# A selective state space layer and an MoE feed-forward on one core: the recurrence over 2048 columns, the state turned by TensorE, C as a scalar per token

## Chip, cores, metric

The kernel runs on 1 core of one Trainium2 chip. The metric is device time in microseconds of a whole execution, as the median of the runs shown.

## What is computed

Two layers over x of 4 sequences of 512 tokens with 512 features. The first is a selective state space layer with 512 channels and 16 states a channel, gated and added to x; the second is a mixture of experts (2 shared, 4 of 16 routed). The change is in the first. Per sequence:

```
u     = silu(conv4(in_proj(ctx)))                      # 512 channels x 512 tokens
B, C, dt = x_proj(u)                                   # 16 x 512, 16 x 512, 16 x 512
delta = softplus(dt_proj(dt) + dt_bias);  A = -exp(A_log)
for t:                                                 # for each channel and state n
    state = state * exp(delta_t * A) + delta_t * u_t * B_t[n]
    y_t   = sum_n state[n] * C_t[n]
y = (y + D * u) * silu(z);   x2 = x + y^T
```

z is the normalised x, read in the same memory order, with 512 channels by 512 places. The second layer works on the layer-normed x2.

## The kernel before

Memory has channels on the 128 partitions and tokens in the free dimension: 4 channel tiles `e` (ET = 4) of 512 tokens (L). `LC` = 4 is the number of 128-token tiles, `DS` = 16 the states, `NB` = 4 the sequences (called batches here), `b` the one at work. The stage is a chain of engines that count each other's steps with semaphores. The order on each engine is written out by hand: `scan(b, e)` runs over four groups `q` of four states `r`, the middle groups in hardware loops (`quads`).

For each pair of channel tile and state:

- ScalarE (`decay`, L771) writes exp(delta * A) into one of four PSUM banks `dA`; delta, u and du = delta * u lie in SBUF in `ring`, two halves for two batches.
- GpSimd (`scan`, L585) writes `dBu` = du * B in SBUF for two states at once (128x1024), from `Bb`, B broadcast to all partitions. Each waits for the scan that last read its half of `dBu`.
- VectorE (`recur`, L1220) runs the recurrence with tensor_tensor_scan over 512 columns, in place in the PSUM bank.
- VectorE (`weigh`, L1229) multiplies by the broadcast `Cb` into `hc`, in SBUF.
- TensorE (`add`, L1006) sums the 16 states with an identity product into a PSUM bank `yp`, which began with D * u (L999).

At a channel tile's end VectorE multiplies by silu(z) (`gated`, L1191). After a batch TensorE turns y (L962) and VectorE adds it to x (`add_x`, L1195). `bc_dram` carries B and C to memory and back, broadcast in four parts each.

Beside it on the same engines go the next batch's projections (L926, L936, L947), the three taps of its convolution on VectorE (`conv`, L1175, u and xin both in SBUF), its step sizes on GpSimd (`step_size`, L568 and L570, both inputs in SBUF) and on ScalarE, silu of u and z, and for the batch before the moments (L1147), the reciprocal root on GpSimd (`power`, L563), the normalised rows (`high` on ScalarE, `low` on VectorE, L1204, both inputs in SBUF), their turning (L975) and the gate (L987).

```
dve.tensor_tensor_scan(dA[r][:], dA[r][:], dBu[:, (r // 2) % 2, r % 2, :], 0.0, ALU.mult, ALU.add)
dve.tensor_tensor(hc[:, r, :], dA[r][:], Cf[:, bass.ds(q * (4 * L) + r * L, L)], ALU.mult)
pe.matmul(yp[n % 2][:], ident[:], hc[:, r, :], start=False, stop=False, skip_group_check=True)
pool.tensor_tensor(dBu[:, s, :, :], src, Bb[:, bass.ds(q * 4 + 2 * s, 2), :], ALU.mult)
```

Then come the experts: expert weights are split into two half-precision parts by ScalarE (L837, L842) and VectorE (`lo_up`, L1288), TensorE multiplies (L1061, L1076), GpSimd adds the results to the output by indirect DMA. The weights of the first block are loaded while the last batch is still in the recurrence; its first product waits for `lo_up`, and TensorE's first step there, `scan_over`, for all work of the recurrence.

## Time and profile before

| | us |
|---|---|
| median of 3 runs | 1362.57 (1362.3 to 1372.44) |
| the profiled execution | 1362.59 |
| its span | 1360.8 |
| VectorE busy | 1083.2 (80%) |
| TensorE matmul busy | 1149.0 (84%) |
| ScalarE busy | 727.8 (53%) |
| GpSimd busy | 715.8 (53%) |
| mean granted clock | 0.947 of full |

PE is TensorE's matmul, PEld its weight load, DVE is VectorE, ACT ScalarE, POOL GpSimd; a q behind a name is its sequencer, and SPq issues DMAs. Shares over the whole span mix the recurrence with the experts, so the stages are to be read one by one.

### The profile page before, as it was taken

What the parts mean: (1) busy time and instruction counts of PE and PEld (TensorE: products, weight loads), DVE (VectorE), ACT (ScalarE), POOL (GpSimd) and SP (SyncE); (2) the same over time, 40 slices, a digit from 0 to 9 for tenths busy, and PEclk for the clock granted to TensorE, in tenths of its full rate; (3) what the DMA queues carried; (4) which work ended last, traced back from release to release, by engine and by line L of the source; (5) the groups of instructions that cost most, each with busy time, mean ns of one, the idle gap of its engine ahead of it and who ended that gap; (6) DMA issues with size and microseconds to landing.
All of it is one profiled execution on the core that took longest, in us unless ns stands there. A gap on an engine that the chain in (4) does not pass through costs nothing.

```text
span 1360.8 us, 22645 instructions
## 1 busy us (share of the span) xinstructions
PE 1149.0 (84%) x7363; PEld 708.0 (52%) x7363; DVE 1083.2 (80%) x1678; ACT 727.8 (53%) x1204; POOL 715.8 (53%) x383
## 2 busy tenths in 40 slices
PE   6767676776678667669899799999999999999995
PEld 2212122322232123247677578778777787777774
DVE  3889998999999999974787626677678878887873
ACT  5444644555445544353122225666667777777772
POOL 1656674566546866611235425556555555465543
PEclk8889988989798999999999899999999999999998
DMA  4500330124010502043336327889989999999993
GB/s 139 224 18 0 145 118 25 70 83 172 23 65 31 224 31 103 0 134 76 57 63 169 52 47 202 254 243 261 256 238 299 288 301 299 300 296 295 308 288 49
DMA packets 56571, 212.61 MB, mean 156 GB/s; under 512 B 7731, under 2 KB 7859, under 8 KB 45507
## 3 DMA queue, kind: packets, MB, share of 16 engines
q1 hardware_dynamic: 33920, 160.53, 33.6%
q0 software_dynamic: 22304, 49.82, 18.7%
q10 hardware_dynamic: 288, 1.57, 0.3%
q8 instruction: 28, 0.46, 0.1%
q14 instruction: 31, 0.23, 0.1%
HBM read 173.62 MB, written 38.27 MB: 156 GB/s over the span
## 4 chain that ended last, share of the span: by engine, by line
PE 46%; DVE 27%; issue 12%; ACT 6%; DMA 5%; DVEq 2%; POOL 1%; ACTq 0%; SPq 0%; POOLq 0%
PE pu L1061 26%; DVE dA L1220 13%; PE py L1076 11%; DVE hc L1229 4%; PE yp L1006 4%; DMA Cb<-bc_dram 3%; DVE ring L1175 2%; PE tp L1085 2%; DVE up_hl L1288 1%; DMA out<-yb,meta 1%; DVE stat L1147 1%; ACT xT L863 1%; DVE in_tile L1495 1%; PE pp L936 1%; DVE a L1305 1%
## 5 line engine op out<-in xcount | busy, mean ns | idle before, releaser
L1061 PE MATMUL pu<-xT,up_hl 128*128 128x256 f16 (+3 forms) x4608 | 455.3, 260 | 22.2 <-ACT xT L863 11.2
L1061 PEld LDWEIGHTS pu<-xT,up_hl 128*128 128x128 f16 (+1 forms) x4608 | 415.0, 107 | 74.1 <-issue 37.1
L1006 PE MATMUL yp<-hc,ident 128*128 128x512 f32 x512 | 310.8, 707 | 156.9 <-DVE hc L1229 156.6
L659 POOL DMA_INDIRECT out<-yb,meta x111 | 235.4, 2120 | 363.7 <-DVE yb L1318 222.0
L585 POOL TENSOR_TENSOR dBu<-ring,Bb 128x1024 f32<-128x1024 f32 x128 | 301.0, 2353 | 187.6 <-DVE dA L1220 179.5
L1220 DVE TENSOR_TENSOR_SCAN dA<-dA,dBu 128x512 f32<-128x512 f32 x256 | 310.2, 1217 | 33.9 <-ACT dA L771 17.8
L1006 PEld LDWEIGHTS yp<-hc,ident 128*128 128x128 f32 x512 | 86.3, 206 | 364.5 <-DVE hc L1229 352.4
L771 ACT ACTIVATE dA<-ring,negA 128x512 f32<-128x512 f32 x256 | 171.7, 686 | 152.7 <-DVE hc L1229 152.3
L1076 PE MATMUL py<-dn_hl,a_hl 128*128 128x512 f16 (+1 forms) x999 | 226.2, 379 | 0.0
L1288 DVE SCALAR_TENSOR_TENSOR up_hl<-up_raw,up_hl 128x704 f16<-128x704 f32 x200 | 176.7, 884 | 14.4 <-ACT up_hl L837 14.1
L1229 DVE TENSOR_TENSOR hc<-dA,Cb 128x512 f32<-128x512 f32 x256 | 170.8, 672 | 0.0
L837 ACT ACTIVATE up_hl<-up_raw 128x704 f16<-128x704 f32 x200 | 155.1, 778 | 7.4 <-DVE yv L1191 7.4
L850 ACT ACTIVATE sg<-pu 128x256 f32<-128x256 f32 (+2 forms) x192 | 66.6, 347 | 154.5 <-PE pu L1061 154.3
L1076 PEld LDWEIGHTS py<-dn_hl,a_hl 128*128 128x128 f16 (+1 forms) x999 | 95.0, 97 | 103.8
L856 ACT ACTIVATE a_hl<-a 128x256 f16<-128x256 f32 (+2 forms) x192 | 74.0, 385 | 125.0 <-DVE a L1305 124.2
L648 POOL DMA_INDIRECT xg<-rows_dram,tok_of x79 | 127.8, 1617 | 24.1 <-issue 24.1
L1318 DVE TENSOR_SCALAR yb<-py,meta 128x512 f32<-128x512 f32 x111 | 82.6, 748 | 56.2 <-PE py L1076 55.8
L1305 DVE SCALAR_TENSOR_TENSOR a<-pu,sg 128x256 f32<-128x256 f32 (+2 forms) x192 | 73.4, 382 | 59.9 <-ACT sg L850 57.9
L1311 DVE TENSOR_TENSOR a_hl<-a,a_hl 128x256 f16<-128x256 f32 (+2 forms) x192 | 73.3, 382 | 23.9 <-ACT a_hl L856 23.9
L863 ACT ACTIVATE xT<-tp 128x1024 f16<-128x1024 f16 x95 | 91.7, 1006 | 1.0 <-PE tp L1085 1.0
L1295 DVE SCALAR_TENSOR_TENSOR dn_hl<-dn_raw,dn_hl 128x1024 f16<-128x1024 f32 x50 | 62.1, 1241 | 36.4 <-ACT dn_hl L844 36.4
L842 ACT ACTIVATE dn_hl<-dn_raw 128x1024 f16<-128x1024 f32 x50 | 52.8, 1057 | 28.9 <-PE py L1076 27.1
(174 smaller groups left out, 756.9 us busy)
## 6 DMA issues: line engine op xcount, KB each, us to landing
up_raw<-in_upT SPq DMA_DIRECT2D x50, 1408.0 KB, 7.6
dn_raw<-in_downA SPq DMA_DIRECT2D x50, 512.0 KB, 5.4
Bb<-bc_dram SPq DMA_DIRECT2D x16, 1024.0 KB, 4.7
Cb<-bc_dram SPq DMA_DIRECT2D x16, 1024.0 KB, 5.9
dn_raw<-in_downB SPq DMA_DIRECT2D x50, 192.0 KB, 7.1
out<-xs SPq DMA_DIRECT2D x16, 256.0 KB, 2.0
rows_dram<-row SPq DMA_DIRECT2D x16, 256.0 KB, 2.0
xg<-rows_dram SPq DMA_DIRECT2D x8, 512.0 KB, 3.9
```

The lines of the kernel that those rows point to most:

```text
L585: pool.tensor_tensor(dBu[:, s, :, :], src, Bb[:, bass.ds(q * 4 + 2 * s, 2), :], ALU.mult).then_inc(dbu_ready, 1)
L648: pool.indirect_dma_start(out=xg[b.s][:, t, :].bitcast(U32), out_offset=None, in_=rows_dram[:, :], in_offset=bass.IndirectOffsetOnAxis(ap= ...
L659: pool.indirect_dma_start(out=out[:, :], out_offset=bass.IndirectOffsetOnAxis(ap=meta[:, b.m + t, 1:2], axis=0), in_=yb[:, b.s, t, :], in_ ...
L771: act.activation(dA[r][:], delta[:, b % 2, e, :], ACT.Exp, scale=negA[:, bass.ds(q * 4 + (e * DS + r), 1)]).then_inc(dA_ready, 1)
L837: act.activation(up_hl[:, b.s, 0, k, :], up_raw[b.s][:, k, :], ACT.Copy, scale=WS).then_inc(up_hi, 1)
L863: act.activation(xT[:, b.x, :, t * P:(t + 1) * P], tp[t][:], ACT.Copy).then_inc(xT_ready, 1)
L1006: pe.matmul(yp[n % 2][:], ident[:], hc[:, r, :], start=False, stop=False, skip_group_check=True).then_inc(sum_done, 1)
L1061: mm = pe.matmul(pu[c][0:m, half * TB:half * TB + b.w], up_hl[:, b.s, w, k, half * I + at:half * I + at + m], xT[:, b.x, v * KT + k, 0:b.w ...
L1076: mm = pe.matmul(py[t][:], a_hl[0:m, b.s, v, c, t * P:(t + 1) * P], dn_hl[0:m, b.s, w, c, :], start=(j == 0), stop=(j == len(steps) - 1))
L1220: dve.tensor_tensor_scan(dA[r][:], dA[r][:], dBu[:, (r // 2) % 2, r % 2, :], 0.0, ALU.mult, ALU.add).then_inc(scan_done, 1)
L1229: dve.tensor_tensor(hc[:, r, :], dA[r][:], Cf[:, bass.ds(q * (4 * L) + r * L, L)], ALU.mult).then_inc(hc_ready, 1)
L1288: dve.scalar_tensor_tensor(out=up_hl[:, b.s, 1, k, :], in0=up_raw[b.s][:, k, :], scalar=WS, in1=up_hl[:, b.s, 0, k, :], op0=ALU.mult, op1= ...
```

## The change

The loops are exchanged: the state `s` is outside, and one step `g = 16 b + s` takes all four channel tiles at once.

- ScalarE writes exp(delta * A) of four tiles into `dA`, now in SBUF with two halves. Column 0 of tiles 1 to 3 is zeroed once, and the exponential leaves it out, so one scan over 2048 columns starts afresh at each tile.
- GpSimd writes `dBu` for 2048 columns in one instruction, with B of one state repeated over four tiles.
- VectorE makes one scan over 2048 columns, from `dA` and `dBu` into `h`, all three in SBUF with two halves.
- TensorE turns the state: 16 transposes of 128x128 (`turn_h`) into four PSUM banks `hT`, one for each 128-token tile, with tokens on the partitions. C is then a scalar of each partition (`CT`, from a product of its own, `c_turned`).
- Token tiles 0 and 1 (TS = 2): ScalarE copies scaled by C into `hs` (`scale`), TensorE adds them up in PSUM (`add`, banks `yT`). Token tiles 2 and 3: VectorE multiplies by C and adds to `acc` in SBUF (`weigh`).
- silu(z) is turned by TensorE and copied by ScalarE (`szT`); `finish` gates and adds to x for the whole batch with eight VectorE instructions. y is no longer turned.
- C's broadcast, its buffer and its transfers go; `bc_dram` becomes `b_dram`. D * u comes from products with u as weights (`skip`).
- The taps of the convolution keep their sum in a PSUM bank until the last. Batch 0's step sizes move to VectorE, those of batches 1 to 3 stay on GpSimd, at states 12 to 14 of the batch before.
- The hardware loops of this stage become straight code. The experts stay the same but for the order of their first waits: TensorE's first step also waits for the complete x2.

```diff
-        dA = [pb(f"dA{i}") for i in range(4)]
-        yp = [pb(f"yp{i}") for i in range(2)]
+        dA = sb("dA", [P, 2, ET, L])
+        dBu = sb("dBu", [P, 2, ET, L])
+        h = sb("h", [P, 2, ET, L])
+        hT[1], yT[1], hT[2], hT[3], yT[0], hT[0] = [pb(n) for n in ("hT1", "yT1", "hT2", "hT3", "yT0", "hT0")]
...
@@ gpsimd
+            def step(b, s):
+                g = DS * b + s
+                if s % 4 == 0:
+                    pool.wait_ge(b_ready, 16 * (4 * b + s // 4 + 1))
+                if s == 0:
+                    pool.wait_ge(du_ready, 4 * b + ET)
+                wait(pool, scan_done, per_step(g - 2))
+                pool.tensor_tensor(dBu[:, g % 2], du[:, b % 2], Bb[:, s:s + 1, :].to_broadcast([P, ET, L]),
+                                   ALU.mult).then_inc(dbu_ready, 1)
+            def beside(b, s):
+                if b and s == 2:
+                    power(2 * b)
+                if b + 1 < NB:
+                    if s == 12:
+                        step_size(b + 1, 0)
+                    if s == 13:
+                        power(2 * b + 1)
+                        step_size(b + 1, 1)
+                    if s == 14:
+                        step_size(b + 1, 2)
+                        step_size(b + 1, 3)
+            for g in range(NB * DS):
+                if g + 1 < NB * DS:
+                    step(*divmod(g + 1, DS))
+                beside(*divmod(g, DS))
@@ scalar
+                if e == 0:
+                    wait(act, scan_done, per_step(g - 2))
+                lo = 1 if e else 0
+                act.activation(dA[:, g % 2, e, lo:], delta[:, b % 2, e, lo:], ACT.Exp,
+                               scale=negA[:, e * DS + s:e * DS + s + 1]).then_inc(dA_ready, 1)
...
+            def scale(g, c):
+                act.wait_ge(h_turned, LC * g + c + 1)
+                wait(act, sum_done, k + 1 - TS)
+                act.activation(hs[:, c, :], hT[c][:], ACT.Copy,
+                               scale=CT[:, b % 2, c, s:s + 1]).then_inc(hs_ready, 1)
...
+            for g in range(NB * DS):
+                if g + 1 < NB * DS:
+                    for e in range(ET):
+                        decay(g + 1, e)
+                beside(*divmod(g, DS))
+                for c in range(TS):
+                    scale(g, c)
@@ tensor
+                for e in range(ET):
+                    mm = pe.transpose(hT[c][:, e * P:(e + 1) * P], h[:, g % 2, e, c * P:(c + 1) * P], ident[:])
+                mm.then_inc(h_turned, 1)
...
+                pe.wait_ge(hs_ready, k + 1)
+                pe.matmul(yT[c][:], ident[:], hs[:, c, :], start=False, stop=(s == DS - 1),
+                          skip_group_check=True).then_inc(sum_done, 1)
@@ vector
+            def recur(g):
+                dve.wait_ge(dbu_ready, per_step(g))
+                dve.wait_ge(dA_ready, ET * (g + 1))
+                wait(dve, h_turned, LC * (g - 1))
+                flat = lambda a: a[:, g % 2].rearrange("p e l -> p (e l)")
+                dve.tensor_tensor_scan(flat(h), flat(dA), flat(dBu), 0.0, ALU.mult, ALU.add).then_inc(scan_done, 1)
...
+                sums = acc[:, b % 2, c - TS, :]
+                dve.scalar_tensor_tensor(out=sums if s < DS - 1 else hT[c][:], in0=hT[c][:],
+                                         scalar=CT[:, b % 2, c, s:s + 1], in1=sums,
+                                         op0=ALU.mult, op1=ALU.add).then_inc(weighed, 1)
...
+                for c in list(range(TS, LC)) + list(range(TS)):
+                    dve.tensor_tensor(bank[c][:], bank[c][:], szT[:, c, :], ALU.mult).then_inc(gated_ok, 1)
+                for c in range(LC):
+                    dve.tensor_tensor(xs[:, b % 2, c, :], bank[c][:], xs[:, b % 2, c, :], ALU.add).then_inc(x2_ready, 1)
...
+            def beside(b, s):
+                if b:
+                    if s == 0:
+                        finish(b - 1)
+                    if s == 1:
+                        moments(b - 1)
+                    if s == 2:
+                        norm_scale(2 * b)
+                    if 5 <= s <= 8:
+                        low(b - 1, s - 5)
+                    if s == 9:
+                        keep_logits(b - 1, pp[0])
+                if b + 1 < NB:
+                    if 1 <= s <= 4:
+                        conv(b + 1, s - 1)
+                    if s == 12:
+                        moments(b + 1)
+                    if s == 13:
+                        norm_scale(2 * b + 1)
...
+            for g in range(1, NB * DS):
+                recur(g)
+                for c in range(TS, LC):
+                    weigh(g - 1, c)
+                beside(*divmod(g, DS))
```

`per_step(g)` is g + 4 (the first step counts four times, as it runs tile by tile).

## Rows read from the trace of the kernel before

**Rows 1.** Stages: length, busy time and count of each engine, clock, DMA share, GB/s
```profile
0.00:37.70 37.70, 26.64 (x37) 8.72 (x38) 12.79 (x28) 23.37 (x34) 7.26 (x14) 0.79 0.38 133
37.70:584.10 546.40, 390.07 (x824) 130.86 (x822) 525.31 (x649) 264.99 (x376) 341.33 (x163) 0.91 0.22 82
584.10:1360.80 776.70, 732.26 (x6504) 568.44 (x6503) 545.06 (x1002) 439.43 (x795) 367.17 (x207) 0.98 0.75 209
```
**Rows 2.** Groups of 37.7 to 584.1 us: busy us, mean ns, idle before and its releaser
```profile
L1220 DVE TENSOR_TENSOR_SCAN dA<-dA,dBu 128x512 f32<-128x512 f32 x256 | 310.2, 1217 | 33.9 <-ACT dA L771 17.8 <-POOL dBu L585 15.9
L585 POOL TENSOR_TENSOR dBu<-ring,Bb 128x1024 f32<-128x1024 f32 x127 | 298.7, 2353 | 185.4 <-DVE dA L1220 179.5 <-DMA Bb<-bc_dram 5.8
L771 ACT ACTIVATE dA<-ring,negA 128x512 f32<-128x512 f32 x255 | 171.0, 686 | 152.7 <-DVE hc L1229 152.3
L1229 DVE TENSOR_TENSOR hc<-dA,Cb 128x512 f32<-128x512 f32 x255 | 170.2, 672 | 0.0
...
L568 POOL TENSOR_TENSOR ring<-ring (+1 forms) x15 | 19.0, 1269 | 0.0
...
L711 ACT ACTIVATE sz<-xs,nmr,rstd 128x512 f32<-128x512 f32 x12 | 8.8, 802 | 0.0
...
L563 POOL TENSOR_TENSOR rstd<-veps,powexp 128x4 f32<-128x4 f32 x6 | 6.1, 1014 | 13.1 <-DVE veps L1152 13.1
```
**Rows 3.** Timeline in batch 3, VectorE and TensorE: start, duration
```profile
577.73 1.21 DVE L1220 TENSOR_TENSOR_SCAN dA<-dA,dBu 128x512 f32<-128x512 f32 x1
577.86 1.13 PE L1006 MATMUL yp<-hc,ident 128*128 128x512 f32 x2 [0.59 <-DVE hc L1229]
578.86 0.67 DVE L1229 TENSOR_TENSOR hc<-dA,Cb 128x512 f32<-128x512 f32 x1
579.45 1.21 DVE L1220 TENSOR_TENSOR_SCAN dA<-dA,dBu 128x512 f32<-128x512 f32 x1
```
**Rows 4.** Timeline: two VectorE instructions with both inputs in SBUF, and GpSimd
```profile
190.36 2.35 POOL L585 TENSOR_TENSOR dBu<-ring,Bb 128x1024 f32<-128x1024 f32 x1
191.42 1.84 DVE L1175 SCALAR_TENSOR_TENSOR ring<-xin,taps,ring 128x512 f32 x1
...
255.03 2.35 POOL L585 TENSOR_TENSOR dBu<-ring,Bb 128x1024 f32<-128x1024 f32 x1 [1.00 <-DVE dA L1220]
256.05 1.89 DVE L1204 TENSOR_TENSOR row<-xn,row 128x512 f16<-128x512 f32 x1
```
**Rows 5.** Single lines, whole span: durations in ns, least, median, most
```profile
L1204 DVE TENSOR_TENSOR row<-xn,row x16: 676/693/1895, 231.5 to 612.4; 128x512 f16<-128x512 f32 x16
L1175 DVE SCALAR_TENSOR_TENSOR ring<-xin,taps,ring x48: 745/752/2674, 12.7 to 358.8; 128x512 f32<-128x512 f32 x30, 128x512 f32 x18
L585 POOL TENSOR_TENSOR dBu<-ring,Bb x128: 2337/2352/2367, 35.2 to 577.3; 128x1024 f32<-128x1024 f32 x128
```
**Rows 6.** Timeline: scan, dBu after it, instructions of other kinds beside dBu
```profile
183.94 1.23 DVE L1220 TENSOR_TENSOR_SCAN dA<-dA,dBu 128x512 f32<-128x512 f32 x1
185.37 2.35 POOL L585 TENSOR_TENSOR dBu<-ring,Bb 128x1024 f32<-128x1024 f32 x1 [3.46 <-DVE dA L1220]
187.38 0.68 DVE L1195 TENSOR_TENSOR xs<-pp,xs 128x512 f32<-128x512 f32 x1
192.52 0.60 PE L962 MATMUL pp<-ident,yv 128*128 128x128 f32 x4
...
141.46 2.37 POOL L585 TENSOR_TENSOR dBu<-ring,Bb 128x1024 f32<-128x1024 f32 x1 [1.02 <-DVE dA L1220]
142.47 2.46 DVE L1147 BATCH_NORM_STATS2 stat<-xs 128x6 f32<-128x512 f32 x4
```
**Rows 7.** Scans of the routing, both inputs in SBUF, 256 and 16 columns
```profile
L1426 DVE TENSOR_TENSOR_SCAN cum_t<-keep,count x1: 692/692/692, 674.4 to 674.4; 128x256 f32<-128x256 f32 x1
L1439 DVE TENSOR_TENSOR_SCAN small_to<-ones,small_e x1: 192/192/192, 677.4 to 677.4; 128x16 f32<-128x16 f32 x1
```
**Rows 8.** Groups of 200 to 330 us: a table load
```profile
L711 ACT ACT_TABLE_LOAD x1 | 1.3, 1283 | 0.0
```
**Rows 9.** Timeline of the start: ScalarE's three tiles, first dBu
```profile
35.08 1.49 ACT L730 ACTIVATE ring<-ring 128x1536 f32<-128x1536 f32 x1
35.25 2.35 POOL L585 TENSOR_TENSOR dBu<-ring,Bb 128x1024 f32<-128x1024 f32 x1 [2.17 <-DMA Bb<-bc_dram]
```
**Rows 10.** Timeline of the recurrence's end
```profile
582.88 1.21 DVE L1220 TENSOR_TENSOR_SCAN dA<-dA,dBu 128x512 f32<-128x512 f32 x1
592.39 0.68 DVE L1195 TENSOR_TENSOR xs<-pp,xs 128x512 f32<-128x512 f32 x1
593.00 0.88 DVE L1288 SCALAR_TENSOR_TENSOR up_hl<-up_raw,up_hl 128x704 f16<-128x704 f32 x1
593.93 8.03 PE L1061 MATMUL pu<-xT,up_hl 128*128 128x256 f16 x72 [2.05 <-DVE up_hl L1288]
596.29 0.38 DVE L1150 BATCH_NORM_AGGREGATE mv<-stat 128x2 f32<-128x6 f32 x4
596.71 0.17 DVE L1152 TENSOR_SCALAR veps<-mv 128x4 f32<-128x4 f32 x1
```

More of the change, by code:

```diff
@@ L18 @@
 NB = 4
+TS = 2
 L = 512
@@ L1093, in turn @@
                 down(cur)
-            for c in range(LC):
-                turn_y(NB - 1, c, 2)
             scan_over(pe)
             pe.wait_ge(ident16_ok, 2)
+            pe.wait_ge(x2_ready, NT)
             turn_xg(blk(0))
@@ L1333, in turn @@
                 weigh_y(cur)
-            gated(4 * NB - 1)
+            for c in range(TS, LC):
+                weigh(NB * DS - 1, c)
+            finish(NB - 1)
             for c in range(LC):
-                add_x(NB - 1, c, 2)
                 lo_up(blk(0), c)
```

693 lines of the change are left out of this document (333 added, 360 removed).

## Prediction

> **What bounds the kernel now.** Begin with the table of stages [rows 1]. The recurrence runs from 37.7 to 584.1 us; in it VectorE is busy for 525.3 of 546.4 us and nothing else comes near. From 584.1 us on TensorE bounds the experts (732.3 of 776.7 us), and the change does not touch them. Then the groups of the recurrence stage [rows 2]: VectorE's 256 scans (310.2 us) and 256 products with C (170.2 us) are its bulk, and GpSimd's 128 products dBu are busy for 298.7 us beside them. ScalarE, TensorE and GpSimd have long idle times there, mostly put down to VectorE. The steady timeline [rows 3] gives the pace: a scan is recorded with 1.21 us but the product starts 1.13 us after it, the next scan 0.59 us after that. So 1.72 us for one state of one channel tile, 6.9 us for one state of all four tiles, 440 us for the 256 pairs; the rest of the 546 us is side work on the same engine. Per state of four tiles the stage now costs 546.4/64 = 8.54 us.
>
> The view that decides this case is that of GpSimd beside VectorE [rows 4 to 6]. A VectorE instruction with both inputs in SBUF does not run while a GpSimd product runs. `low` normally takes 0.68 us; the one issued at 256.05 us, with dBu running from 255.03 to 257.38, ends at 257.94: 0.56 us after GpSimd, just what 512 columns need. A tap of `conv` issued at 191.42 beside dBu (190.36 to 192.71) ends at 193.26, 0.55 us after it, against 0.75 undisturbed. It made no progress before that. Instructions with one input in PSUM or with one input only pass untouched beside the same dBu: `add_x` takes 0.68 us at 187.38, four bn_stats 2.46 us at 142.47 [rows 6]. GpSimd's own durations hold within 1% (2337 to 2367 ns) [rows 5], so it is VectorE that waits. Now dA is in PSUM, so neither the scan nor the product with C has two SBUF inputs; only taps and `low` pay.
>
> **The change, part by part.** *The scan.* Four scans of 512 become one of 2048. Scans of 16, 256 and 512 columns took 0.19, 0.69 and 1.22 us [rows 2, 7]: 2.08 ns a column and 0.16 fixed. That gives 4.43 us for 2048 (4.35 to the next start), against 4 x 1.13 now: nothing gained or lost in VectorE's own time, some 0.2 us a state. But the scan now reads dA and dBu, both in SBUF.
>
> *The product with C.* Four VectorE products (4 x 0.59 us) become two `scalar_tensor_tensor` of 512 columns on a PSUM source, some 0.67 us apart (a tap takes 0.75 us, the spacing is 0.08 less, as with the scan), so 1.35 us; the other two tokens' tiles go over ScalarE and TensorE. By VectorE's time alone a state falls from 6.9 to 4.35 + 1.35 = 5.7 us. One input is in PSUM, so these run beside GpSimd.
>
> *GpSimd.* dBu for 2048 columns: 512 take 1.27 us and 1024 take 2.35 us [rows 2, 5], so 2.12 ns a column and 0.18 fixed: 4.52 us (upper bound two of today's, 4.70). It waits for scan g-2, and starts 0.20 us after a scan ends (scan to 185.16, dBu from 185.37) [rows 6]. `step_size` stays on it for three batches, 24 x 1.27 = 30.5 us, and the power six times, 6 x 1.01 = 6.1 us [rows 2].
>
> *How the two meet.* If scan g-1 ends at T, dBu of g+1 is released at once and starts at T+0.20. VectorE first has its two products of the state before (to T+1.35) and then issues scan g, which finds GpSimd at work until T+4.72. The scan then needs 2048 x 2.08 = 4.27, plus 0.02 as seen in [rows 4]: it ends at T+9.01. The next dBu was waiting for exactly that end. So a state costs 0.20 + 4.52 + 4.29 = 9.01 us, and each engine waits for the other although both buffers are double. Issue order cannot break this, as there are always two products between scans on VectorE and none between dBus on GpSimd.
>
> The Trainium skill, "SBUF — State Buffer", section "Who interferes with whom", states that a DVE instruction with two SBUF inputs contends with a GpSimd instruction that reads SBUF and that the second to issue blocks fully; the trace agrees for `scalar_tensor_tensor` and `tensor_tensor` [rows 4, 6], and has no scan of this kind beside GpSimd. By that rule the sum is the one below; if the scan were exempt it would be the first rival. The page makes the lock hold in the other direction too, which no row of this trace shows; here it would cost nothing, as GpSimd waits for the scan's end anyway.
>
> *What hides in those 9 us.* VectorE has 4.72 - 1.35 = 3.4 us free a state. Three taps (2.3 us, now on PSUM, so their waits for GpSimd go) and moments of the next batch (2.46 + 0.4 + 0.2, with gaps 3.2 [rows 10]) fit. Two places do not: `finish` (8 x 0.61 = 5.0) overruns by 1.6 us in three batches, and moments with a tap group in one state (5.5) by 2.1 us in two: 9.0 us. `low` reads two SBUF tiles: it waits for GpSimd and delays the scan by its 0.58 us, 12 times: 7.0 us. ScalarE has per state four exponentials (about 0.64 apart [rows 2]) and two scaled copies, which I take at the 0.69 us of an exponential (bounds 0.59 to 0.81, plain copy and `high`): 3.9 us; its worst side work, silu_z (4 x 0.75) with two table loads (2 x 1.28) and a copy (6.2 us in all) [rows 2, 8], makes 10.1, but dA has a whole scan of slack (from the end of scan g to the start of scan g+2, 13.7 us). TensorE has 16 transposes (4 in 0.60 us [rows 6]) and two identity products (1.12 us recorded for a pair of passes [rows 3]): 4.6 us. Both are hidden. Of the new waits, `norm_scale` stands on VectorE's queue behind a power that GpSimd runs after its dBu, so at T+1.2 of the next period at worst, while VectorE is in its products; and TensorE's turning of tiles 2 and 3 waits in a batch's first state for `finish` (to T+6.4), where the scan that reuses that half of h comes at T+13.7. Both 0. If the cover of ScalarE were gone, its overrun would cost 4 us twice a batch. The 16 broadcasts of C and 16 MB of traffic go, but nothing waited for them: worth 0. Straight code in place of loops: 0, as no wait in the stage is put down to a sequencer; up to 5 us either way.
>
> *Start.* dBu waits for B as now, landed at 35.25 us [rows 9]. From there to the end of scan 2, what excludes each other is: dBu 4 x 1.27 and 3 x 4.52, batch 0's step sizes on VectorE 6 x 0.55, scans 4 x 1.13 and 2 x 4.3, together 35.1 us; with 1 us for waiting on ScalarE's exponential and logarithm of three tiles (1.5 us each) the third scan ends at about 71 us.
>
> *Sum.* 71 + 61 x 9.01 (549.6) + step sizes 30.5 + 12 handovers between their halves at 0.2 (2.4) + powers 6.1 + `low` 7.0 + overruns 9.0 = 675.6 us for the end of the last scan, against 584.1 now [rows 1, 10]: +91.5. The step sizes count in full, since one of the two engines always holds the port.
>
> *Tail.* Now the last scan ends at 584.1 and the residual is complete at 593.1, with three lo_up in between, the first expert product at 593.9 [rows 10]. Afterwards: transposes and last products to 3.5 us after the scan, eight instructions of `finish` to 8.3, four lo_up (4 x 0.82) to 11.6, against 9.8 now: +1.8 us. The profiled execution took 1362.59 us for a span of 1360.8, equal to the median (1362.57). 1362.6 + 91.5 + 1.8 = **1456 us**.
>
> Bounds of this case. Down: a handover of 0 and the scan's fixed part wholly hidden, -12 us; half of the power and step sizes hidden, -18. Up: dBu at 4.70, +11; a handover of 0.4, +12; ScalarE's overruns uncovered, +12. So 1426 to 1491.
>
> **The rivals.** *The scan is not blocked* (other side). It uses each input only every second cycle, so it could do without what GpSimd holds; the mechanism lies in the scan alone and decides if it progresses beside dBu at over half its rate. Then VectorE bounds: the first state is done at 44.5 (ScalarE's logarithm at 38.7, then three tiles' step sizes and scans at 1.9 each), 63 x 5.7 = 359, side work in three batches (finish 15, moments 19, taps 28, `low` 7, rest 1) 70, and ScalarE's two blocks of table loads a batch beyond the 2.3 us of slack, 18: the last scan ends at 492, 92 earlier, so 1362.6 - 92 + 1.8 = 1272 us (1255 to 1300). For it: only that no row shows such a scan blocked. Against: both other instruction kinds are blocked without any progress, one of them (`low`) with plain operands.
>
> *The scan shares*: it runs at half rate beside dBu. From T+1.35 to T+4.72 it does 1.7 us of its 4.3, a state takes 7.3 us, 61 of them 104 us less: 1352 us, no measurable change.
>
> *Something worse than alternation*: the software side of GpSimd starts later after long scans, or the port passes back and forth between step sizes and scans with gaps. With 0.7 us more a state it is 1499 us; the constant 0.2 us of handover speaks against.
>
> **How the numbers follow.** Alternation 0.81, of it nine tenths in 1426 to 1491; not blocked 0.14; sharing 0.03; worse 0.02. The likeliest gives 1456. The range 1405 to 1495 takes in nearly all of the first case (0.79) and a little of its neighbours. A difference under 1% is about what a measurement here cannot tell from none. Faster by over 1%: 0.14; within: 0.03; slower by over 1%: 0.83.
>
> **What would show it.** In the changed profile: (1) scans of 128x2048 recorded with some 7.6 us (issued at T+1.35, ended at T+9.0) rather than 4.43, each ending 4.3 us after the end of a dBu; (2) dBu near 4.5 us, starting 0.2 us after a scan; (3) a period of 9.0 us in quiet states, and longer ones in the last states of batches 0 to 2, where the step sizes are; (4) the recurrence ends near 676 us; (5) after it the stage keeps its 777 us within a few; (6) ScalarE and TensorE under 60% busy in the recurrence. Scans of 4.43 us that overlap dBu would prove me wrong in the main step.

## The result, and the profile after

| | us |
|---|---|
| median before, 4 runs | 1362.87 (1362.3 to 1372.44) |
| median after, 4 runs | 1451.75 (1449.39 to 1454.66) |
| ratio, 95% interval | 1.0636 (1.0585 to 1.0686) |
| profiled execution after, its span | 1451.03, 1449.0 |

The change costs 6.4%. The forecast was 1456 us with a range of 1405 to 1495, so it came out 4 us high. The first view is the table of stages of the changed kernel from its first scan of 2048 columns on (length, then busy time and count of PE, PEld, DVE, ACT, POOL, granted clock, DMA share, GB/s); it answers to [rows 1].

```profile
52.20:664.60 612.40, 414.68 (x1772) 283.90 (x1772) 571.16 (x324) 341.49 (x525) 373.68 (x92) 0.80 0.11 41
664.60:1449.00 784.40, 734.93 (x6503) 570.26 (x6503) 548.56 (x1007) 441.37 (x797) 368.38 (x207) 0.97 0.74 207
```

The last scan ends at 664.6 us instead of 584.1 (+80.5), and what follows it takes 784.4 us instead of 776.7 (+7.7): together the +88.2 us of the span. VectorE shows 571 us busy in 612, which looks like an engine at its limit. The groups of that stretch, beside [rows 2], say what the busy time is made of.

```profile
L1255 DVE TENSOR_TENSOR_SCAN h<-dA,dBu 128x2048 f32<-128x2048 f32 x63 | 367.0, 5825 | 33.9 <-POOL dBu L573 33.9
L573 POOL TENSOR_TENSOR dBu<-ring,Bb 128x2048 f32<-128x2048 f32 x62 | 285.0, 4600 | 228.1 <-DVE h L1255 222.2 <-DMA Bb<-b_dram 4.4 <-DVE h L1260 1.2
...
L1241 DVE TENSOR_TENSOR row<-xn,row 128x512 f16<-128x512 f32 x12 | 47.6, 3963 | 0.0
...
L555 POOL TENSOR_TENSOR rstd<-veps,powexp 128x4 f32<-128x4 f32 x6 | 22.3, 3712 | 0.6
```

A mean over unlike instructions misleads, so look at least, median and most (ns) of single lines:

```profile
L1255 DVE TENSOR_TENSOR_SCAN h<-dA,dBu x63: 4393/5450/8701, 52.2 to 660.2; 128x2048 f32<-128x2048 f32 x63
L573 POOL TENSOR_TENSOR dBu<-ring,Bb x63: 4482/4538/8556, 45.8 to 650.1; 128x2048 f32<-128x2048 f32 x63
L1241 DVE TENSOR_TENSOR row<-xn,row x16: 681/3947/4014, 258.0 to 696.8; 128x512 f16<-128x512 f32 x16
L1212 DVE SCALAR_TENSOR_TENSOR nmr<-mv,rstd x8: 157/858/4110, 14.9 to 680.1; 128x4 f32<-128x4 f32 x8
L1197 DVE TENSOR_SCALAR veps<-mv x8: 170/526/2826, 11.6 to 678.8; 128x4 f32<-128x4 f32 x8
```

A scan takes 4.39 us at its shortest (4.43 by the prediction's fit) and up to 8.70; `low` takes 0.68 or 3.95. The excess is waiting that the records count as busy. Where it comes from is seen in the timeline of a quiet part of batch 0, that is, of states without side work (start, duration; VectorE's rows, then GpSimd's), the counterpart of [rows 3, 6]:

```profile
133.39 7.66 DVE L1255 TENSOR_TENSOR_SCAN h<-dA,dBu 128x2048 f32<-128x2048 f32 x1
140.97 1.38 DVE L1273 SCALAR_TENSOR_TENSOR acc<-hT,CT,acc 128x512 f32<-128x512 f32 x2
142.27 7.72 DVE L1255 TENSOR_TENSOR_SCAN h<-dA,dBu 128x2048 f32<-128x2048 f32 x1
...
141.19 4.51 POOL L573 TENSOR_TENSOR dBu<-ring,Bb 128x2048 f32<-128x2048 f32 x1 [4.43 <-DVE h L1255]
150.07 4.53 POOL L573 TENSOR_TENSOR dBu<-ring,Bb 128x2048 f32<-128x2048 f32 x1 [4.36 <-DVE h L1255]
```

The scan issued at 142.27 ends at 149.99, 4.29 us after the dBu that ended at 145.70: its whole length lies behind GpSimd's end. The next dBu starts 0.08 us later. Their records overlap, but the scan gets nothing done while dBu runs, and the period is 0.08 + 4.54 + 4.29 = 8.91 us. Below, "the lock" is short for this: a VectorE instruction with two SBUF inputs stands still while a GpSimd instruction that reads SBUF runs, and the other way round. Another place shows it with `low` (rows of 256 to 266 us): it, too, waits for dBu, and the scan behind it is free to run at once in its short form.

```profile
256.84 4.54 POOL L573 TENSOR_TENSOR dBu<-ring,Bb 128x2048 f32<-128x2048 f32 x1 [4.36 <-DVE h L1255]
257.99 3.94 DVE L1241 TENSOR_TENSOR row<-xn,row 128x512 f16<-128x512 f32 x1
261.85 4.41 DVE L1255 TENSOR_TENSOR_SCAN h<-dA,dBu 128x2048 f32<-128x2048 f32 x1
```

The lock holds the other way as well. A step size of GpSimd, 1.27 us when alone, issued while a scan runs (182.16 to 187.63):

```profile
182.16 5.47 DVE L1255 TENSOR_TENSOR_SCAN h<-dA,dBu 128x2048 f32<-128x2048 f32 x1 [4.29 <-POOL dBu L573]
...
183.43 5.27 POOL L563 TENSOR_TENSOR ring<-ring 128x512 f32<-128x512 f32 x1
```

**The ledger of the recurrence.** The end of each scan less the end of the one before gives a period for each state. Scan 2 ends at 69.70 us, the last at 664.57; the 61 periods between are, in us:

```
batch 0, states 3 to 15: 8.96 8.91 8.91 8.90 8.98 8.89 8.91 8.89 8.94 8.90 11.27 6.41 11.06
batch 1, states 0 to 15: 17.03 10.75 12.25 11.29 8.91 8.90 9.50 9.57 9.50 9.51 8.89 8.96 8.91 11.28 6.41 11.06
batch 2, states 0 to 15: 17.03 10.75 11.22 11.27 8.91 8.92 9.51 9.57 9.51 9.51 8.89 8.94 8.90 11.28 6.41 11.05
batch 3, states 0 to 15: 17.04 10.75 8.99 9.66 8.91 8.90 9.51 9.57 9.50 9.51 8.91 8.96 8.91 8.91 8.89 5.63
```

That is 61 x 8.91 = 543.5 us and 51.4 us above it: 3 x 10.1 around the step sizes (states 13 to 0), 3 x 1.84 behind `finish` (state 1), 3.3 + 2.3 + 0.1 behind moments and taps (state 2), 2.4 + 2.4 + 0.8 behind power and norm_scale (state 3), 3 x 2.45 for `low` (6 to 9), less 3.3 in the last period, beside which no dBu runs.

**Behind the recurrence**: the first 20 us as one row of the table of stages after the change, two rows of TensorE's timeline in them, and the row of the same 20 us before it.

```profile
664.60:684.60 20.00, 14.04 (x94) 10.94 (x95) 15.24 (x29) 11.17 (x16) 4.02 (x17) 0.74 0.56 188
```

```profile
672.98 1.86 PE L1131 MATMUL tp<-ident,xg 128*128 128x128 f16 x16 [4.67 <-DVE xs L1289]
676.12 10.20 PE L1107 MATMUL pu<-xT,up_hl 128*128 128x256 f16 x72 [1.27 <-ACT xT L876]
```

```profile
584.10:604.10 20.00, 13.79 (x113) 11.02 (x112) 13.37 (x28) 11.94 (x19) 4.02 (x17) 1.00 0.58 188
```

Before, the first 72 expert products began 9.8 us after the last scan and took 8.03 us [rows 10] at a granted clock of 1.00, the level of 2.4 GHz. Now they begin 11.5 us after it and take 10.20 us, in a stretch granted 0.74, so partly at 1.2 GHz; TensorE had idled 4.67 us ahead of the turning (672.98) and 1.27 us ahead of the products. That idle time is the change's own order of waits: before, TensorE turned the first expert input at 590.83, 2.2 us ahead of the complete residual (593.07), in 1.06 us; now it does so at 672.98, 0.25 us behind it (672.73), in 1.86 us. For the start of the products it is worth only some 0.2 us, as the last lo_up ends at 675.94. Of the 7.7 us 1.7 are the later start and 2.2 the slower first group; the scan `cum_t` of the routing is 4.4 us late (94.7 us behind the last recurrence scan, 90.3 before), and the other 3.3 us come later in the stage, in no one place that I could name.

The row of TensorE's turning in the kernel before:

```profile
590.83 1.06 PE L1085 MATMUL tp<-ident,xg 128*128 128x128 f16 x16
```

### The profile page after: what moved, and what is told of

Same layout as the page of the kernel before. It is cut to its first block, busy times and chain, and to the rows that moved or that the text cites. A ratio compares the mean times of both kernels' runs of the same rounds, so it can differ in the third digit from the quotient of the medians.

```text
span 1449.0 us, 23477 instructions
## 1 busy us (share of the span) xinstructions
PE 1182.7 (82%) x8355; PEld 871.6 (60%) x8355; DVE 1149.6 (79%) x1369; ACT 812.7 (56%) x1366; POOL 756.5 (52%) x315
## 4 chain that ended last, share of the span: by engine, by line
PE 35%; DMA 10%; DVE 7%; issue 5%; ACT 3%; POOL 2%; DVEq 0%; ACTq 0%; POOLq 0%
PE pu L1107 22%; PE py L1122 10%; DMA out<-yb,meta 8%; DVE h L1255 4%; PE tp L1131 2%; POOL out L652 2%; DMA xg<-rows_dram,tok_of 1%; ACT dA L768 1%; PE hT L1041 1%; PE pr L1170 1%; DVE in_tile L1541 1%; ACT up_hl L850 1%; ACT xT L876 1%; DVE yb L1363 0%; DVE up_hl L1333 0%
## 5 line engine op out<-in xcount | busy, mean ns | idle before, releaser
L573 POOL TENSOR_TENSOR dBu<-ring,Bb 128x2048 f32<-128x2048 f32 x63 | 290.4, 4613 | 228.1 <-DVE h L1255 222.2
L1255 DVE TENSOR_TENSOR_SCAN h<-dA,dBu 128x2048 f32<-128x2048 f32 x63 | 367.0, 5825 | 33.9 <-POOL dBu L573 33.9
L1041 PE MATMUL hT<-ident,h 128*128 128x128 f32 x1024 | 177.6, 345 | 173.2 <-DVE h L1255 154.2
L1041 PEld LDWEIGHTS hT<-ident,h 128*128 128x128 f32 x1024 | 158.5, 182 | 201.6 <-DVE h L1255 178.8
L778 ACT ACTIVATE hs<-hT,CT 128x512 f32<-128x512 f32 x128 | 84.1, 686 | 162.7 <-PE hT L1041 162.4
L1052 PE MATMUL yT<-hs,ident 128*128 128x512 f32 x256 | 150.7, 717 | 26.9 <-ACT hs L778 26.8
L768 ACT ACTIVATE dA<-ring,negA 128x511 f32<-128x511 f32 (+1 forms) x256 | 163.8, 715 | 15.5 <-POOL ring L560 12.6
L641 POOL DMA_INDIRECT xg<-rows_dram,tok_of x79 | 130.8, 1656 | 24.1 <-issue 23.8
L1052 PEld LDWEIGHTS yT<-hs,ident 128*128 128x128 f32 x256 | 55.7, 243 | 71.9 <-ACT hs L778 38.6
```

The source lines that it names most:

```text
L573: pool.tensor_tensor(dBu[:, g % 2], du[:, b % 2], Bb[:, s:s + 1, :].to_broadcast([P, ET, L]), ALU.mult).then_inc(dbu_ready, 1)
L641: pool.indirect_dma_start(out=xg[b.s][:, t, :].bitcast(U32), out_offset=None, in_=rows_dram[:, :], in_offset=bass.IndirectOffsetOnAxis(ap= ...
L768: act.activation(dA[:, g % 2, e, lo:], delta[:, b % 2, e, lo:], ACT.Exp, scale=negA[:, e * DS + s:e * DS + s + 1]).then_inc(dA_ready, 1)
L1041: mm = pe.transpose(hT[c][:, e * P:(e + 1) * P], h[:, g % 2, e, c * P:(c + 1) * P], ident[:])
L1052: pe.matmul(yT[c][:], ident[:], hs[:, c, :], start=False, stop=(s == DS - 1), skip_group_check=True).then_inc(sum_done, 1)
L1255: dve.tensor_tensor_scan(flat(h), flat(dA), flat(dBu), 0.0, ALU.mult, ALU.add).then_inc(scan_done, 1)
```

## Experiments

All ratios are to the kernel before on the same chip. The runs come from several chips, so a difference of a few us between two medians says little; the ends of scans and the periods, each from one profiled execution, say more. The diffs are to the changed kernel unless said otherwise, and show only the lines that matter.

### 1. GpSimd only writes

This leaves the product du * B out: dBu is a constant, so this GpSimd instruction reads no SBUF, and the output is not the layer's.

```diff
-                pool.tensor_tensor(dBu[:, g % 2], du[:, b % 2], Bb[:, s:s + 1, :].to_broadcast([P, ET, L]),
-                                   ALU.mult).then_inc(dbu_ready, 1)
+                pool.memset(dBu[:, g % 2], 0.001).then_inc(dbu_ready, 1)
```

> The changed kernel, but from state 1 on GpSimd only writes a constant (0.001) into dBu for 2048 columns in place of the product; so the recurrence has a constant input and the output is not the layer's. GpSimd's instruction then reads no SBUF; everything else, the two-input scan and all waits between the engines too, stays. Theory (the scan is held out by what GpSimd reads through): no scan is held beside a dBu; quiet states go from 8.91 us to 4.33 + 1.30 = 5.6 us, scans are recorded with 4.41 us, only those beside a step size or the power are longer; the recurrence ends near 490 to 510 us in place of 664.6, the time near 1290. If any GpSimd instruction holds the scan out, reading or not, a state costs the writing (some 1.8 us, from 0.52 us for 512 columns) plus 4.28, so 6.2 us, and scans are recorded longer than 4.4; about 530 us and 1320. If the scan is slow for another reason (the chain over ScalarE and TensorE), the period stays 8.9 and the time 1450.

Measured: 1304.14 us (1302.98 to 1305.3), ratio 0.957 (0.9542 to 0.9599). Scans by line, and a piece of timeline:

```profile
L1254 DVE TENSOR_TENSOR_SCAN h<-dA,dBu x63: 4390/4416/5475, 48.0 to 513.4; 128x2048 f32<-128x2048 f32 x63
```

```profile
453.42 1.81 POOL L573 MEMSET dBu<- 128x2048 f32 x1 [3.83 <-DVE h L1254]
454.58 4.41 DVE L1254 TENSOR_TENSOR_SCAN h<-dA,dBu 128x2048 f32<-128x2048 f32 x1
```

The scan is issued while the memset still runs (to 455.23) and takes its 4.41 us all the same; held to the memset's end it would have taken some 0.5 us more. So it is not only that GpSimd's instruction is shorter. The median scan is 4.42 against 5.45, the quiet period 5.63 against 8.91. So in quiet states VectorE, ScalarE and TensorE can keep the 5.7 us that the prediction gives them, and GpSimd's reading is what holds the scans. The few scans of up to 5.48 us stand beside step sizes, which still read SBUF. The last scan ends at 517.9 us where I expected 490 to 510, and the time is 14 us above the 1290 expected; that was not followed up. The Trainium skill, "SBUF — State Buffer", section "Who interferes with whom", lets a VectorE instruction with two SBUF inputs contend only with a GpSimd instruction that reads SBUF; the memset agrees.

### 2. More work for VectorE

```diff
+                wait(dve, extra, k - 1)
+                dve.bn_stats(spare[:, c - TS, :], Ddiag[:].rearrange("p e l -> p (e l)")).then_inc(extra, 1)
                 dve.scalar_tensor_tensor(out=sums if s < DS - 1 else hT[c][:], in0=hT[c][:],
```

> The changed kernel with two more VectorE instructions in each state, bn_stats over 512 columns of a constant (one SBUF input, 0.61 us apart, results unused): 126 of them, 77 us of VectorE work more. Theory (the port bounds, VectorE has 3.3 us free in a quiet state): quiet states stay at 8.9 us; only the states already filled (finish, moments with a tap group, those of the step sizes in which the scan is not held) grow by up to 1.2 us, about 20 of 63, so +10 to +25 us. Rival (VectorE's own busy time bounds): +1.2 us in every state, +77 us, quiet period 10.1 us.

Measured: 1461.02 us (1460.76 to 1461.29), ratio 1.0722 (1.0691 to 1.0753). The added group and a quiet state:

```profile
L1276 DVE BATCH_NORM_STATS2 spare<-Ddiag 128x6 f32<-128x512 f32 x128 | 85.8, 670 | 0.0
```

```profile
132.63 0.66 DVE L1276 BATCH_NORM_STATS2 spare<-Ddiag 128x6 f32<-128x512 f32 x1
132.79 4.54 POOL L575 TENSOR_TENSOR dBu<-ring,Bb 128x2048 f32<-128x2048 f32 x1 [4.36 <-DVE h L1257]
135.12 6.49 DVE L1257 TENSOR_TENSOR_SCAN h<-dA,dBu 128x2048 f32<-128x2048 f32 x1
```

85.8 us of work moved the last scan by 7.9 us (10 to 25 expected; 77 if VectorE's work were the bound). In quiet states the scan's record shrinks from 7.7 to 6.5 us and the period stays at 8.9: the work fits into the time in which VectorE was waiting. It costs mainly where the state was full already (state 1 goes from 10.75 to 11.94). VectorE's 571 busy microseconds are no bound; the alternation is.

### 3 and 4. dBu on VectorE, wholly and three tiles of four

```diff
+                dve.tensor_tensor(dBu[:, g % 2, 0:3], du[:, b % 2, 0:3],
+                                  Bb[:, s:s + 1, :].to_broadcast([P, 3, L]), ALU.mult).then_inc(dbu_mine, 1)
...
-                pool.tensor_tensor(dBu[:, g % 2], du[:, b % 2], Bb[:, s:s + 1, :].to_broadcast([P, ET, L]),
-                                   ALU.mult).then_inc(dbu_ready, 1)
+                pool.tensor_tensor(dBu[:, g % 2, 3:], du[:, b % 2, 3:],
+                                   Bb[:, s:s + 1, :].to_broadcast([P, 1, L]), ALU.mult).then_inc(dbu_ready, 1)
```

(Experiment 3 has all four tiles on VectorE and none on GpSimd.)

> The changed kernel with dBu of states 1 on computed by VectorE itself, in one instruction of 2048 columns ahead of the scan; GpSimd keeps the step sizes and powers. Theory: the 4.6 us of GpSimd leave the alternation and 2.2 us of VectorE come in, with nothing hidden any more: 4.33 + 1.30 + 2.2 = 7.8 us in a quiet state, with all of VectorE's side work (about 70 us) now beside nothing: the recurrence ends near 615 us, the time near 1402. The same work on the engine that was already the busiest makes it faster. Rival (VectorE's busy time bounds the changed kernel): +2.2 us a state, 139 us slower, 1590.

> As the run before it, but GpSimd computes the fourth channel tile of dBu (512 columns, 1.27 us), which fits into the 1.3 us in which VectorE multiplies by C with a PSUM input, and VectorE the other three (1.65 us). Theory: 4.33 + 1.30 + 1.65 = 7.3 us a quiet state, 0.5 us less than with all of it on VectorE, 33 us in all: about 1370, near the kernel before. If GpSimd's short product still catches the port ahead of the scan or of VectorE's product, up to 1.3 us a state more, 1400 to 1450.

Measured: 3: 1425.01 us (1422.65 to 1427.38), ratio 1.0457 (1.0411 to 1.0504). 4: 1397.5 us (1395.24 to 1399.76), ratio 1.0256 (1.021 to 1.0301). A state of experiment 4:

```profile
96.49 1.38 DVE L1287 SCALAR_TENSOR_TENSOR acc<-hT,CT,acc 128x512 f32<-128x512 f32 x2
...
96.65 1.27 POOL L576 TENSOR_TENSOR dBu<-ring,Bb 128x512 f32<-128x512 f32 x1 [8.45 <-DVE h L1259]
97.79 1.75 DVE L1268 TENSOR_TENSOR dBu<-ring,Bb 128x1536 f32<-128x1536 f32 x1
99.62 4.43 DVE L1259 TENSOR_TENSOR_SCAN h<-dA,dBu 128x2048 f32<-128x2048 f32 x1
```

Both beat the changed kernel: 2048 columns of dBu cost 2.28 us on VectorE and 4.54 on GpSimd, and under a lock it is the sum of both engines that counts. In 4, GpSimd's 1.27 us lie beside the products with PSUM inputs, but for the last 0.05 us. Quiet periods are 8.01 and 7.49 us where I expected 7.8 and 7.3: in the rows the scan starts 0.08 us after the end of the product that it needs, where two VectorE instructions that don't depend on each other start some 0.07 us ahead of the other's end. Both lose to the kernel before, since scan, dBu and products together are more VectorE time than its 6.9 us a state. The times came out 23 and 27 us above what I expected. In experiment 3 the last scan ends at 633.9 us, not near 615: 0.2 us in each of 61 states is 13 of these 19 us, and the side work costs 79 us above the quiet period where I had some 70, while scan 2 ends 3 us earlier than in the changed kernel. For experiment 4 it was not taken apart.

### 5. dA in PSUM, scans by tile

With dA in PSUM a scan has one SBUF input, as before the change. It takes two banks, so the turned state has to do with two others, each used twice a state.

```diff
-        dA = sb("dA", [P, 2, ET, L])
+        dA = [hT[3], hT[1]]
+        turned = [hT[0], hT[0], hT[2], hT[2]]
...
+                dve.tensor_tensor_scan(h[:, g % 2, e, :], dA[e % 2][:], dBu[:, g % 2, e, :], 0.0,
+                                       ALU.mult, ALU.add).then_inc(scan_done, 1)
```

> A repair of the changed kernel that computes the same: the scan reads dA from PSUM again. Two of the four banks hT go to it: token tiles 0 and 1 are turned into one bank one after the other, tiles 2 and 3 into another; the scan goes tile by tile (512 columns) over two PSUM banks, in the order scan, scan, product, scan, scan, product on VectorE; ScalarE is at most two exponentials ahead; the last state's sums stay in acc. States stay outside, GpSimd's product of 2048 columns and everything on C stay. Theory (the port): no scan is held by dBu, all are recorded near 1.21 us; a quiet state costs 4 x 1.13 + 1.30 = 5.8 to 5.9 us in place of 8.91; with VectorE's side work of about 22 us a batch and stalls on ScalarE's table loads, now covered by two banks only, the recurrence ends near 520 to 540 us; time 1320 (1300 to 1350), clearly below both kernels. If ScalarE's short lead or TensorE's one bank for two tiles bounds instead, quiet states cost 7 us or more and the time is 1370 to 1420. If the port was not the cause, about 1450.

Measured: 1484.53 us (1482.13 to 1488.9), ratio 1.0885 (1.0845 to 1.0925): the largest miss, 165 us off. Scans by line, and two rows of the table of waits from 50 to 697 us (engine, tile, line, released by; us, times, longest):

```profile
L1260 DVE TENSOR_TENSOR_SCAN h<-dA,dBu x252: 1189/1202/1225, 49.7 to 695.6; 128x512 f32<-128x512 f32 x126
```

```profile
DVE acc L1279 <- PE hT L1044: 147.1, 58, 7.4
...
PE yT L1055 <- ACT hs L780: 120.0, 51, 5.4
```

No scan is held: the longest takes 1.225 us. The lock is gone from them, as expected, and the time is worse, because a chain took its place: a bank is turned, read by ScalarE or VectorE, and only then turned again, and TensorE's side work stood between the turns. VectorE waited 147 us for the turned state. That the order is to blame, and not the lock, is tested by experiment 8. The run also says that the four banks of the change were not spare.

### 6. Step sizes on VectorE in every batch

> The changed kernel with the step sizes of batches 1 to 3 on VectorE, in states 13 (tile 0) and 14 (tiles 1 to 3) of the batch before, as batch 0 already has them; same output. Theory: 24 x 1.27 = 30.5 us leave what alternates, 24 x 0.6 = 14.4 us of two-input VectorE work come in: 16 us faster, 1436. If the price of the step sizes had been hidden (as the rival with VectorE as the bound has it), it is 14 us slower, 1466.

```diff
-                    if s == 12:
-                        step_size(b + 1, 0)
...
+                    if s == 14:
+                        for e in range(1, ET):
+                            step_size(e, b + 1)
```

Measured: 1439.34 us (1439.04 to 1439.65), ratio 1.0543 (1.0503 to 1.0583). The last scan ends 9.3 us earlier, at 655.3; states 13 to 0 cost 7.0 us above the quiet period in place of 10.1, three times. 16 us were expected, 1436 in all. Part of what is missing is `norm_scale` again, which now stands ahead of the first step size: issued at 169.07, it took 4.10 us, to the end of a dBu at 173.15. Still the shorter instruction on the other engine wins, although VectorE is the one that looks full.

### 7. norm_scale behind the taps

> The changed kernel with VectorE's taps ahead of norm_scale in the third state of a batch; same output. norm_scale reads two small SBUF tiles and was recorded with 3.50 us instead of 0.16 beside a dBu, with 2.2 us of taps behind it. Theory: the taps now run while dBu does, norm_scale waits where nothing is behind it but the scan, and the two states concerned go from 11.3 us to about 9.1: 4 us faster in all, 1448, at the edge of what a time can show; the periods of these states decide. Rival (the 11.3 us are due to the power on GpSimd, 1.0 us, and late input for the taps): periods stay above 10.5.

```diff
                 if b:
-                    if s == 2:
-                        norm_scale(2 * b)
...
                     if 1 <= s <= 4:
                         conv(b + 1, s - 1)
+                if b and s == 2:
+                    norm_scale(2 * b)
```

The changed kernel first, then the experiment, at the same state of batch 2:

```profile
389.49 4.53 POOL L573 TENSOR_TENSOR dBu<-ring,Bb 128x2048 f32<-128x2048 f32 x1 [5.61 <-DVE h L1255]
390.56 3.48 DVE L1212 SCALAR_TENSOR_TENSOR nmr<-mv,rstd 128x4 f32<-128x4 f32 x1
393.97 1.53 DVE L1220 SCALAR_TENSOR_TENSOR pp<-xin,taps,pp 128x512 f32<-128x512 f32 x2
...
396.20 4.42 DVE L1255 TENSOR_TENSOR_SCAN h<-dA,dBu 128x2048 f32<-128x2048 f32 x1
```

```profile
389.91 1.25 DVE L1212 SCALAR_TENSOR_TENSOR nmr<-mv,rstd 128x4 f32<-128x4 f32 x1
391.08 4.41 DVE L1255 TENSOR_TENSOR_SCAN h<-dA,dBu 128x2048 f32<-128x2048 f32 x1
```

Four columns (0.16 us alone) took 3.48 us, to GpSimd's end at 394.02, and pushed three taps behind the lock. With the taps ahead, the period of that state falls from 11.3 to 9.04 and 9.03 us in batches 1 and 2, as expected, and the last scan ends 5.1 us earlier (659.5). The median, 1447.91 us (1444.72 to 1451.09), ratio 1.0606 (1.0555 to 1.0657), shows 3.8 us of it; its two runs are too few to tell that from no change, so the evidence is in the periods. They also answer the rival of the expectation (above 10.5).

### 8 to 10. From the PSUM version to one that is faster

Each builds on the one before it, from experiment 5 on. Experiment 8 changes TensorE's order:

```diff
                 turn_h(g, 0)
                 turn_h(g, 2)
+                beside(*divmod(g, DS))
                 turn_h(g, 1)
                 add(g, 0)
-                add(g, 1)
-                beside(*divmod(g, DS))
                 turn_h(g, 3)
+                add(g, 1)
```

> The repair again, computing the same, with only TensorE's order changed: its side work comes right after the turning of tiles 0 and 2, and tile 3 is turned ahead of the second sum, instead of both coming last. In the run before, no scan was held (two scans in 2.33 us), but VectorE waited 143 us for turned tiles: the turning of tile 3, on which the last product of a state waits, stood behind TensorE's second sum and side work, these behind ScalarE's second copy, and that behind the exponential for the scan after next. Theory (that chain, made by my order, hid the gain from the freed port): a quiet state falls to 6 us, the recurrence ends near 530, 1330 (1300 to 1360). Rival (the two shared banks by themselves make a chain as long as the held port's period): quiet states stay over 8 us, 1430 or more.

Measured: 1398.11 us (1392.38 to 1399.38), ratio 1.0249 (1.0222 to 1.0276). It is 86 us less than in 5, so the chain was the cause there, and quiet states take 5.8 us, as expected. But 1330 us were expected, 68 less: states with side work take 8 to 12.7, and the lock had only moved to what still has two SBUF inputs:

```profile
251.87 4.54 POOL L578 TENSOR_TENSOR dBu<-ring,Bb 128x2048 f32<-128x2048 f32 x1 [5.76 <-DVE h L1260]
252.36 4.59 DVE L1246 TENSOR_TENSOR row<-xn,row 128x512 f16<-128x512 f32 x1
```

```profile
L1246 DVE TENSOR_TENSOR row<-xn,row x16: 679/4584/4658, 231.1 to 645.0; 128x512 f16<-128x512 f32 x16
```

`low` now stands right behind the last scan, which is what releases dBu, so it waits 3.9 us each time with all scans behind it. Before the change it had been issued 1.0 us into a dBu of two states, half as long [rows 4]. Experiment 9 puts VectorE's side work between the third and the fourth scan, where dBu can't be running yet:

```diff
+                recur(g, 0)
+                recur(g, 1)
+                weigh(g - 1, 2)
+                recur(g, 2)
                 beside(*divmod(g, DS))
+                recur(g, 3)
+                weigh(g - 1, 3)
```

> The second repair, computing the same, with one shift on VectorE: its side work of a state (all but finish) stands between the third and the fourth scan of 512 columns, in place of behind the last product. In the run before, dBu starts when a state's last scan ends, and the side work right behind it met it: low took 4.60 us instead of 0.68 (12 times), norm_scale 3.75 instead of 0.15 (6 times), the last bit of the moments 1.17 instead of 0.17 (6 times): 75 us in all. By the third scan dBu (4.53 us) is over, and the next cannot start before the fourth. Theory (the port, now against the small instructions): these are recorded near 0.7, 0.2 and 0.2 us; 75 us go, of which some turn into waits for ScalarE, whose lead stays short: 1335 (1320 to 1355), faster than both kernels. Rival (the states of 8 to 12 us are due to ScalarE's two-bank lead and only shown at these instructions): the time stays at 1385 to 1400 with new waits at the scans.

Measured: 1356.34 us over 8 runs (1351.98 to 1363.62), ratio 0.9945 (0.992 to 0.9969). That is 42 us less than in 8, but 21 above the 1335 expected and just outside the range given.

```profile
L1246 DVE TENSOR_TENSOR row<-xn,row x16: 664/668/693, 231.6 to 602.4; 128x512 f16<-128x512 f32 x16
```

```profile
L1225 DVE SCALAR_TENSOR_TENSOR pp<-xin,taps,pp 128x512 f32<-128x512 f32 x24 | 18.1, 755 | 16.9 <-ACT pp L692 16.5
```

`low` is never held now. What is left is that VectorE waits 16.5 us for ScalarE ahead of the taps, as they now come earlier in the state than their input. Experiment 10 puts the taps (one SBUF input, the other in PSUM, so by the lock a dBu beside them should not hold them) behind the last product:

```diff
-                    if 1 <= s <= 4:
-                        conv(b + 1, s - 1)
...
+                if g // DS + 1 < NB and 1 <= g % DS <= 4:
+                    conv(g // DS + 1, g % DS - 1)
```

> The third repair with the three taps of a state back behind its last product, the rest of the side work still between the third and fourth scan; same output. In the run before, the small two-input instructions were no longer held (low 0.67 us), but VectorE waited 16.5 us for the taps' input, as these now came earlier than ScalarE's copy. The taps read one SBUF tile and one PSUM bank, so by the theory they need no place free of dBu. Theory: the 16.5 us go, partly into ScalarE's lead: 1345 (1338 to 1352), 1 to 2% under the kernel before. Rival (ScalarE's exponentials wait for the scans either way and the taps only covered that): 1354 to 1358, no change.

Measured: 1331.45 us over 5 runs (1330.26 to 1337.09) against 1363.67 for the kernel before, ratio 0.9771 (0.9746 to 0.9796): 2.3% under the kernel before and 8% under the changed one. The forecast was 1345 (1338 to 1352), so the gain is larger than I could account for: the last scan ends 25.9 us earlier than in 9 (543.9, not 569.8), of which the waits explain 16.5. The taps run beside dBu now and take 0.74 to 0.76 us each, so they are not held. Scans by line, and `low` between the third and the fourth scan with dBu only behind them:

```profile
L1260 DVE TENSOR_TENSOR_SCAN h<-dA,dBu x252: 1187/1209/1224, 49.6 to 542.7; 128x512 f32<-128x512 f32 x126
```

```profile
501.58 0.67 DVE L1246 TENSOR_TENSOR row<-xn,row 128x512 f16<-128x512 f32 x1
502.16 1.21 DVE L1260 TENSOR_TENSOR_SCAN h<-dA,dBu 128x512 f32<-128x512 f32 x1
...
503.45 4.53 POOL L578 TENSOR_TENSOR dBu<-ring,Bb 128x2048 f32<-128x2048 f32 x1 [2.23 <-DVE h L1260]
503.94 2.33 DVE L1260 TENSOR_TENSOR_SCAN h<-dA,dBu 128x512 f32<-128x512 f32 x2
```

Two scans run beside dBu from 503.94 on in 2.33 us, at full speed. So with the loops exchanged and the state turned the layer can be faster than before. What spoiled it is the lock, into which the decay in SBUF put the scans; in the way shown here the operand had to go back to PSUM, and the order on TensorE and VectorE had to follow (8, 9 and 10 change the order alone), as the move to PSUM by itself made the kernel slower still. What remains in VectorE's waits here is ScalarE's exponential (34.0 us in 12 waits).

## Why the prediction was right, and where it was off

**What bounds it, and the mechanism: right.** A scan with two SBUF inputs stands still while GpSimd's product runs, and the product waits for the scan. The profile shows it (4.29 us of scan behind each dBu), experiment 1 takes the lock away by its cause, experiment 5 by the other input, and 2 shows that VectorE's work is not the bound. The two rivals in which the scan runs beside dBu, wholly or at half rate, are out: in neither would a scan issued beside a dBu end 4.29 us after it, every time. The prediction speaks of a port; what these runs show is who waits for whom.

**The period: 0.10 us too long.** 0.20 + 4.52 + 4.29 was forecast, 0.08 + 4.54 + 4.29 measured. dBu and scan were right to 0.02; the handover was the mis-sized term. The prediction took it from a single pair, the scan that ends at 185.17 and the dBu at 185.37 [rows 6], and calls it constant. It is not: in the same trace at least 45 of the dBus that waited for a scan start 0.07 to 0.09 us after its end, among them the one of [rows 4]:

```profile
253.74 1.22 DVE L1220 TENSOR_TENSOR_SCAN dA<-dA,dBu 128x512 f32<-128x512 f32 x1
255.03 2.35 POOL L585 TENSOR_TENSOR dBu<-ring,Bb 128x1024 f32<-128x1024 f32 x1 [1.00 <-DVE dA L1220]
```

So the better value stood in the trace before. 61 times 0.10 is 6.1 us, the largest part of the 11.0 us by which the last scan came earlier (664.6, not 675.6).

**The start: 71 forecast, 69.7 measured**, 1.3 us.

**The extras: 55.0 forecast, 51.4 measured**, and within them the errors go both ways:

- Step sizes, their handovers and the power at their side: 12.0 us a batch forecast, 10.1 measured. A scan that is issued beside a dBu's last stretch or between step sizes hides some of the joints (state 14 has a period of 6.41).
- `low`: 7.0 forecast, 7.3 measured.
- `finish`: 3 x 1.6 forecast, 3 x 1.84 measured.
- Moments and taps in one state: 2 x 2.1 forecast, 3.3 and 2.3 measured.
- Power and norm_scale in state 2 (period of state 3): 3 x 1.0 forecast for the power, 2.4 + 2.4 + 0.8 measured. **Here a step was wrong**, not only a size: the prediction put norm_scale at 0, since it stands behind the power at a time when VectorE has its products. That goes by what it waits for by semaphore and not by its operands. It has two SBUF inputs and so waits for all of dBu, with three taps behind it. Experiment 7 gave back 2.25 us in each of the two states.
- The last state has no dBu beside it: -3.3 us, which the prediction overlooked.

**ScalarE, TensorE, the broadcasts: 0, as forecast.** In the recurrence after the change VectorE's scans wait for nothing but dBu (33.9 us in 6 waits, in the states of the step sizes), never for dA. ScalarE is busy 56% and TensorE 68% of it (341.5 and 414.7 of 612.4 us); the prediction said under 60% for both. TensorE's lower clock, 0.80 against 0.91 before, is part of that, but not all: in experiment 10, at 0.92, about as many instructions took 386.7 us, which would still be 63% of this stretch.

**The tail: right up to `lo_up`, too small behind it.** The residual is complete 8.2 us after the last scan (8.3 forecast) and lo_up done at 11.3 (11.6). But the expert stage was taken as unchanged but for 1.8 us, and it is 7.7 us longer. The first group of products takes 10.20 us for 8.03, at a granted clock of 0.74 for 1.00, which had no term in the prediction. Nor is this one unlucky execution: in the traces of all ten experiments the stage took 781.5 to 789.7 us, the first 72 products 9.3 to 10.8, and the clock of the first 20 us was 0.69 to 0.83. The recurrence was 11.0 us too long in the forecast and the experts 5.9 too short, which leaves the 5 us between 1456 and the profiled 1451.0: the sum is closer than its parts, and that much of it is luck.

**The range.** 1405 to 1495 left out the rival in which the scan isn't blocked (1255 to 1300) and added a margin to the alternation's own bounds, 1426 to 1491, which held the time too.

## What to carry to other kernels

Before an operand moves from PSUM to SBUF, count the SBUF inputs of each VectorE instruction that reads it and see what GpSimd is reading then. Two engines under such a lock cost the sum of their times, and double buffers did not help here, as each dBu is released by the end of a scan. More buffers, or another order of scans and products, were not run. When instructions must keep two SBUF inputs, small ones above all, put them where GpSimd cannot be running, just ahead of the instruction that releases it, and under the lock give the work to the engine that does it in less time, even if it is the busier one.
